# Rotated queries of an attention block transposed by DMA instead of by TensorE, half a group at a time

**Trace summary.** The page is one execution under the profiler, slowest core; times in us unless marked ns, Lnnn a source line. Parts: engine busy times, 40 slices in busy tenths (PEclk is TensorE's granted clock), DMA queues, the critical chain, the costliest instruction groups (busy, mean ns, idle before and its releaser), DMA issues.

```text
span 1959.1 us, 29685 instructions; the slowest of 8 cores (1947.1 to 1959.1 us)
## 1 busy us (share of the span) xinstructions
PE 1855.1 (95%) x9815; PEld 925.3 (47%) x10004; DVE 991.9 (51%) x2054; ACT 976.8 (50%) x1237; POOL 379.9 (19%) x404
## 2 busy tenths in 40 slices
PE   4899899999979999999999999999999899999997
PEld 2456566666534444444444444444444344444443
DVE  4886666666635785555555555555553121030316
ACT  2452788888892244566666666666662000000004
POOL 0000000000000003444444444444443000000000
PEclk8999999999999999999999999999999999999999
DMA  8640251110146435555554444444448644444457
GB/s 209 151 132 6 48 101 23 23 23 23 32 78 152 129 108 98 104 107 110 111 111 89 89 88 87 87 86 87 86 87 179 144 76 78 79 78 76 76 124 273
DMA packets 41541, 188.48 MB, mean 96 GB/s; under 512 B 4753, under 2 KB 5137, under 8 KB 33073
## 3 DMA queue, kind: packets, MB, share of 16 engines
q0 software_dynamic: 30592, 121.71, 36.1%
q1 hardware_dynamic: 10802, 64.87, 9.8%
HBM read 285.13 MB, written 23.07 MB: 157 GB/s over the span
## 4 chain that ended last, share of the span: by engine, by line
PE 78%; DMA 6%; DVE 6%; issue 5%; ACT 5%; DVEq 0%; SPq 0%; ACTq 0%; POOL 0%; POOLq 0%
PE ps L797 38%; PE ps L805 20%; PE ps L711 6%; PE ps L653 4%; PE ps L673 3%; ACT slab L943 3%; PE ps L589 3%; DMA slab<-dsc 2%; PE ps L538 2%; DMA slab<-xb 2%; DMA slab<-wv_p 1%; PE ps L525 1%; DMA slab<-wk_p 1%; ACT ps L951 1%; PE ps L747 1%
## 5 line engine op out<-in xcount | busy, mean ns | idle before, releaser
L797 PE MATMUL ps<-slab 128*128 128x512 bf16 x3403 | 746.5, 379 | 9.5 <-ACT slab L1006 5.8
L797 PEld LDWEIGHTS ps<-slab 128*128 128x128 bf16 x3472 | 339.4, 98 | 416.4 <-issue 7.8
L805 PE MATMUL ps<-slab 128*128 128x512 bf16 x2007 | 444.6, 382 | 10.3 <-DVE slab L1260 7.9
L805 PEld LDWEIGHTS ps<-slab 128*128 128x128 bf16 x2048 | 201.3, 98 | 253.4 <-issue 14.9
L1006 ACT COPY slab<-ps 128x512 f32<-128x512 f32 x310 | 181.0, 585 | 255.9 <-PE ps L797 255.7
L943 ACT ACTIVATE slab<-ps 128x1024 bf16<-128x1024 f32 (+1 forms) x288 | 272.3, 975 | 33.6 <-PE ps L653 28.6
L869 ACT ACTIVATE lnt<-mv,epsv 128x1 f32<-128x1 f32 x40 | 11.9, 298 | 511.2 <-DVE negm L1438 435.3
L998 ACT ACTIVATE slab<-slab,qt 128x2048 bf16<-128x2048 bf16 x124 | 241.4, 1996 | 20.5 <-DMA slab<-wg_p 19.2
L1260 DVE TENSOR_SCALAR slab<-slab 128x2048 bf16<-128x2048 bf16 x68 | 45.3, 691 | 282.1 <-DMA slab<-wd_p 242.2
L653 PE MATMUL ps<-slab 65*128 65x512 bf16 (+7 forms) x768 | 166.1, 318 | 18.1 <-ACT slab L943 17.5
L1326 DVE TENSOR_TENSOR slab<-ps,slab 128x512 f32<-128x512 f32 x62 | 42.9, 692 | 260.2 <-PE ps L797 254.1
(11 more groups left out here) (115 smaller groups left out, 1645.3 us busy)
## 6 DMA issues: line engine op xcount, KB each, us to landing
slab<-wg_p POOLq DMA_DIRECT2D x64, 512.0 KB, 6.9
slab<-wu_p POOLq DMA_DIRECT2D x64, 512.0 KB, 6.9
slab<-wd_p POOLq DMA_DIRECT2D x64, 512.0 KB, 6.2
slab<-xb SPq DMA_DIRECT2D x16, 1024.0 KB, 6.9
slab<-wq_p POOLq DMA_DIRECT2D x8, 1024.0 KB, 9.6
slab<-wo_p POOLq DMA_DIRECT2D x4, 2048.0 KB, 26.7
slab<-xown SPq DMA_DIRECT2D x8, 1024.0 KB, 8.8
x2scr<-slab SPq DMA_DIRECT2D x8, 1024.0 KB, 6.1
```

The costliest lines, as they stand in the source:

```text
L797: ins = e.matmul(bank(c, chain_bank(n, name)), weight(n, wn)[:, k * 128:(k + 1) * 128], tokens(tn, k), start=(k == 0 and m not in AFTER), ...
L805: return e.matmul(bank(c, DBANK[tt]), hdown(c, ib)[:, tt * 128:(tt + 1) * 128], c.wd[(hq * 16 + i) % DS][:, ic * 512:(ic + 1) * 512], star ...
```

**Old kernel.**

- time, median of 3 runs: 1960.33 us (1958.47 to 1962.35)
- the profiled execution's own time: 1960.84 us
- span of its slowest core: 1959.1 us (cores 1947.1 to 1959.1)
- PE busy: 1855.1 us (95%)
- DVE busy: 991.9 us (51%)
- ACT busy: 976.8 us (50%)
- L653 PE score matmuls, x768: 166.1 us busy
- L673 PE value matmuls, x721: 155.5 us busy
- L589 PE query projection, x1024: 147.5 us busy
- L943 ACT exponentials, x288: 272.3 us busy, 33.6 us idle before them, 28.6 of it for PE's scores

**Reference program.**

```python
# x: [4, 2048, 2048] f32; 32 query heads, 8 key/value heads, head size 64
x = x + layernorm(attn(layernorm(x), wq, wk, wv, wo))
x = x + layernorm(ffn(layernorm(x), gate, gate_scale, up, up_scale, down, down_scale))

def attn(x, wq, wk, wv, wo):
    q = rope((x @ wq).reshape(b, s, 32, 64).transpose(0, 2, 1, 3))
    k = rope((x @ wk).reshape(b, s, 8, 64).transpose(0, 2, 1, 3))
    v = (x @ wv).reshape(b, s, 8, 64).transpose(0, 2, 1, 3)
    # every k and v head serves 4 query heads
    scores = einsum('bhqd,bhkd->bhqk', q, k) / 8, causally masked
    return (softmax(scores) @ v).transpose(0, 2, 1, 3).reshape(b, s, 2048) @ wo
```

**Change tried.** The transposes on TensorE and the copies on VectorE go. SyncE issues, for each half of a group, one DMA transpose from the rotated queries into `qT128`, 128 partitions of the place that `qT` had. For this, `qrot` becomes a buffer of 2 halves x 4 heads x 4 tiles x 128 elements, of which 65 are used, at a place of its own (another one for the last group, since the first lies where the results of heads 24 and up go). Scores wait for the DMA of a half in place of the copies; VectorE's rotation waits for the DMA of the group before in place of the transposes. The loads of `wq`, `wo` and the first feed-forward weights stay where they were; that of `xo[0]` waits for the last DMA transposes.

```diff
-def tr_bank(g, pp):
-    return 4 + pp % 2 if g == 0 else TRBANK[pp]
-def tr_slot(g, pp):
-    return 36 * (g - 1) - QOFF + TRSLOT[pp]
...
+        c.qT128 = [vb((168 + 8 * i) * KB, 4096) for i in range(2)]
...
-        c.qrot = vb(198 * KB, 264 * NP)
+        c.qrot = [vb((144 if g < NG - 1 else 152) * KB, 4096).rearrange("p (f h t r) -> p f h t r", f=2, h=4, t=4)
+                  for g in range(NG)]
...
 def sp_program(c, e):
...
-    e.wait_ge(s.q_mm, 7 * NP)
+    for g in range(NG):
+        if g >= 2:
+            e.wait_ge(s.s_mm, 36 * (g - 1))
+        for hf in range(2):
+            e.wait_ge(s.q_rot, g * 2 + hf + 1)
+            e.dma_start_transpose(out=c.qT128[g % 2][:, hf * 2048:(hf + 1) * 2048].rearrange("p (a t) -> p a t", a=16),
+                                  in_=c.qrot[g][:, hf].rearrange("p h t r -> p (h t r)")).then_inc(s.q_in[hf], 16)
+    for hf in range(2):
+        e.wait_ge(s.q_in[hf], 16 * NG)
     e.dma_start(out=c.xo[0], in_=c.xown[0:128, :]).then_inc(s.xo_in[0], 16)
...
 def q_mms(g, p, lo, hi):
...
-                if p == 7:
-                    e.wait_ge(s.q_ev, g * 4 + 1)
-                elif g > 1 and p in (0, 2, 3):
-                    e.wait_ge(s.q_ev, (g - 1) * 4 + (2, 0, 3, 4)[p])
...
-    def q_trs(g, pp):
-        e.wait_ge(s.q_rot, g * 2 + pp // 2 + 1)
...
-        for pl in range(2):
-            for hh in range(4):
-                q0 = (2 * pp + pl) * 264 + hh * 66
-                ins = e.transpose(b[:, hh * 256 + pl * 128:hh * 256 + (pl + 1) * 128],
-                                  c.qrot[:, q0:q0 + 65], c.eye_b[:])
-        ins.then_inc(s.q_tr, 1)
...
-    q_trs(0, 0)
-    q_trs(0, 1)
     def scores(i):
...
         if st == 0:
-            e.wait_ge(s.q_ev, g * 4 + 2)
+            e.wait_ge(s.q_in[0], 16 * (g + 1))
         if st == 2:
-            e.wait_ge(s.q_ev, g * 4 + 4)
+            e.wait_ge(s.q_in[1], 16 * (g + 1))
...
             for cc, q0, n, off in STEPS[st][b]:
+                at = (q0 // 512) * 2048 + (h % 4) * 512 + q0 % 512
                 ins = e.matmul(bank(c, 2 * (i % 2) + b)[:, off:off + n],
                                c.kT[:, g * 2048 + cc * 128:g * 2048 + (cc + 1) * 128],
-                               c.qT[g % 2][:, (h % 4) * 1024 + q0:(h % 4) * 1024 + q0 + n],
+                               c.qT[g % 2][:, at:at + n],
...
     def q_rope(g, p):
         e.wait_ge(s.q_mm, g * NP + p + 1)
-        if g >= 1:
-            e.wait_ge(s.q_tr, (g - 1) * 4 + p // 2 + 1)
-        dst = c.qrot[:, p * 264:(p + 1) * 264].rearrange("p (h r) -> p h r", h=4)[:, :, 0:64]
+        if g == 0 and p % 4 == 0:
+            e.wait_ge(s.xt_tr, NX - 1 + p // 4)
+        elif g == NG - 1 and p == 0:
+            e.wait_ge(s.q_mm, (NG - 1) * NP)
+        elif 1 <= g < NG - 1 and p % 4 == 0:
+            e.wait_ge(s.q_in[p // 4], 16 * g)
+        dst = c.qrot[g][:, p // 4, :, p % 4, 0:64]
...
-    def q_ev(g, pp):
-        e.wait_ge(s.q_tr, g * 4 + pp + 1)
-        if g >= 2:
-            e.wait_ge(s.s_mm, 36 * (g - 1))
-        e.tensor_copy(out=c.qT[g % 2].rearrange("p (h q) -> p h q", h=4)[:, :, pp * 256:(pp + 1) * 256],
-                      in_=bank(c, tr_bank(g, pp), parts=65).bitcast(BF16).rearrange("p (h q) -> p h q", h=4)
-                      ).then_inc(s.q_ev, 1)
...
     def att(h, ch):
...
+        if h == 24 and ch == 0:
+            for hf in range(2):
+                e.wait_ge(s.q_in[hf], 16 * (NG - 1))
```

More of the change, by code:

```diff
@@ L34 @@
 QSTART = [0, 4, 9, 13, 18, 22, 27, 31]
-TRSLOT = [29, 34, 43, 47]
-TRBANK = [7, 6, 6, 7]
 BOUND = 8
@@ L122 @@
 eye_rdy ln_mv ln_rstd ln_done xt_tr xt_ev k_mm v_mm k_rd k_rot v_ev kt_tr kt_ev
-kn_rdy kn_t kn_diag kn_b q_mm q_rd q2_rdy c_rdy q_rot q_tr q_ev
+kn_rdy kn_t kn_diag kn_b q_mm q_rd q2_rdy c_rdy q_rot
 s_mm exp_done mask_done pv_mm den_rdy att_done
@@ L129 @@
 self_dve self_act self_pool""".split()
-GROUPS = [("x_in", XS), ("wk_in", 4), ("wq_in", 2), ("xo_in", 2), ("x2_st", 2),
+GROUPS = [("x_in", XS), ("wk_in", 4), ("wq_in", 2), ("q_in", 2), ("xo_in", 2), ("x2_st", 2),
           ("x2_in", NP), ("wc_in", 2), ("w_in", WB),
@@ L682, in pe_program @@
             scores(i)
-        if i == -QOFF + 6:
-            q_trs(0, 2)
-            q_trs(0, 3)
         if i >= LAG:
@@ L688, in pe_program @@
         for g in range(1, NG):
-            for pp in range(4):
-                if i == tr_slot(g, pp):
-                    q_trs(g, pp)
             for p in range(NP):
@@ L700, in l3_tr @@
         if p == 0:
-            e.wait_ge(s.q_ev, NG * 4)
+            e.wait_ge(s.q_rd, NG * NP)
         else:
@@ L1156, in q_bound @@
         e.wait_ge(s.c_rdy, g * 2 + hf + 1)
-        dst = c.qrot[:, hf * 1056:(hf + 1) * 1056].rearrange("p (a r) -> p a r", r=66)[:, :, 64]
-        e.tensor_scalar(out=dst, in0=c.cg[:], scalar1=-1.0, scalar2=None, op0=OP.mult).then_inc(s.q_rot, 1)
-    def q_ev(g, pp):
-        e.wait_ge(s.q_tr, g * 4 + pp + 1)
-        if g >= 2:
-            e.wait_ge(s.s_mm, 36 * (g - 1))
-        e.tensor_copy(out=c.qT[g % 2].rearrange("p (h q) -> p h q", h=4)[:, :, pp * 256:(pp + 1) * 256],
-                      in_=bank(c, tr_bank(g, pp), parts=65).bitcast(BF16).rearrange("p (h q) -> p h q", h=4)
-                      ).then_inc(s.q_ev, 1)
+        dst = c.qrot[g][:, hf].rearrange("p h t r -> p t h r")[:, :, :, 64]
+        e.tensor_scalar(out=dst, in0=c.cg.rearrange("p (t h) -> p t h", t=4), scalar1=-1.0, scalar2=None, op0=OP.mult).then_inc(s.q_rot, 1)
     for t in range(NK):
@@ L1202, in dve_program @@
     q_bound(0, 1)
-    q_ev(0, 0)
-    q_ev(0, 1)
     def masks(i):
@@ L1232, in dve_program @@
                 att(h, ch)
-        if i == -QOFF + 7:
-            q_ev(0, 2)
-            q_ev(0, 3)
         for g in range(1, NG):
-            for pp in range(4):
-                if i == tr_slot(g, pp) + 1:
-                    q_ev(g, pp)
             for hf in range(2):
```

**Effect.** The edit cost 1.2% of the run time.

| | before | after |
|---|---|---|
| time, median | 1959.57 us (1958.47 to 1962.35) | 1987.62 us (1984.29 to 1994.22) |
| span of the slowest core | 1959.1 us | 1988.2 us |
| median of the eight cores' spans | 1952.0 us | 1979.5 us |
| mean granted clock, die 0 / die 1 | 0.991 / 0.991 | 0.981 / 0.984 |

The change makes the kernel slower: the medians are 28.1 us apart, and the ratio is 1.0115, with a 95% interval of 1.0061 to 1.0169. All of the loss arises in attention. On the profiled cores the output projection begins at 625.6 us and not at 592.1, 33.5 us later; the rest of the span is no longer than before (1362.6 us against 1367.0).

A forecast was written before the change was run, and what follows sets the result against it. The prediction took TensorE and ScalarE to share the limit in attention (39.66 and 37.87 of 42 us busy); 9 us saved less 1 us for two second halves gave 8 us, so 1952 us, range 1940 to 1974.

The forecast's parts named there:

- 9 us for the seven interleaved groups: Attention: removing PE's transposes, 14.6 us of them in the seven groups interleaved with attention, saves 9 us.
- 60%: Interleaved groups: share of PE's 14.6 us of transposes counted as saved, since steps already waiting for exponentials give nothing.
- its term of nothing: Group 0's second half: by DMA at 203 to 208 us, paid by 2 us of transposes and 2.5 us idle; net zero.
- the term for the two second halves beside the wo loads: Second halves of groups 1 and 7, in slices with DMA at 9 tenths: 1 us charged for both.
- the slack of 12 to 14 us: Attention: halves are wanted 9 to 11 steps after their bound is written, at about 1.3 us a step; most transposes hidden.
- the forecast's sum: Whole change: 9 us saved less 1 us for the second halves of groups 1 and 7, 8 us gained.
- The way to slower that the prediction named: Attention: transposes take 20 us or more or starve behind wo loads, second halves stall PE about 5 us each; near 1985 us.

**Why the prediction was wrong: a transpose beside a big load waits for its packets, not for its bytes.**

The main cause: the DMA transpose of a half is 2048 packets of 256 bytes, 128 turns on each of 16 DMA engines, and the loads of the output projection's weights (wo) travel in packets of one row, 16 KB. While both queues have work, the transpose gets one packet for one packet of the load (196 against 197 in 18 us), so it stands nearly still until the load is through, and lands after 31.8 us where 5.0 is the median. Two of sixteen transposes met wo loads, those of the second halves of groups 1 and 7, and PE stood still for 17.38 and 16.77 us for them. Cutting the load's rows into packets of 1 KB, at the same bytes, left the pace at one for one (1663 against 1674 packets in 12 us), and brought the slowest landing to 22.8 us and all of PE's waits for transposes from 37.1 to 17.7 us, although the loads themselves became no shorter. Keeping the loads clear of all transposes made the slowest landing 7.1 us, and the kernel 1951.72 us, 0.9929 (0.9896 to 0.9962) of before; without the executions in which one pair of cores came late, 9.3 us or 0.5% faster than before. The Trainium skill, "DMA: Bandwidth & Descriptors", section "Queues, rings and completion order", says that each DMA engine goes round between its queues packet by packet. The counts of these traces agree.

Point by point:

- That PE and ScalarE share the limit in attention, and that PE's 65 ns transposes would give back only a part, was right. Forecast was 9 us for the seven interleaved groups; between 300 and 520 us the changed kernel did 166 steps where it had done 162, 1.2 us a group, or 8.3 us for seven. That PE's saving would count for 60% was an estimate without a row behind it, and its closeness is in part luck.
- That a DMA transpose takes 4 to 10 us, and is hidden where nothing stands in its way, was right: the median is 5.0 us, and of the 14 halves of groups 1 to 7 only two made PE wait.
- That group 0's second half would not be hidden, but come out about even, was right to within a microsecond: PE waited 2.98 us for it, and the third step began at 206.25 us and not at 205.39. The forecast had read 204.52 us for the latter, which is the start of the second step's scores; its term of nothing doesn't change by that.
- The step that failed is the term for the two second halves beside the wo loads. It was put at 1 us for both, although the DMA view of the kernel before had the engines at nine tenths in just those slices, and 26.7 us for such a load to land. It measured 34.15 us of waiting. The transpose of group 1's second half was issued 14.6 us ahead of the wait for it, about the slack of 12 to 14 us that was forecast, so what failed is the landing, 31.8 us and not 4 to 10. The forecast gives no working for its 1 us. Engines shared by bytes would have been near it, since half of the rate only doubles 5 us; they are shared by packets, of 256 bytes against 16 KB, and the sizes of the packets stand in no term of it.
- With the wait came a second cost that the sum had no term for: TensorE, which had stood still for 17 us, was granted 0.50 of its clock, the 1.2 GHz level, for the next 6.3 us of full work. At half speed that is about 3 us for each collision, worked out from these two numbers. With both, the forecast's sum would have been 9 - 34 - 2 x 3, a loss of 31 us. The two medians of the time differ by 28.1 us, the cores' spans by 27.5 us in the median, and the ratio of 1.0115 is a loss of 23 us. The 34 us are those of the core that waited longest (37.1 us in all); the core with the least waited 28.3 us in all.
- The way to slower that the prediction named was a transpose that takes 20 us or starves behind the wo loads. The starving was right, but not that each second half stalls by 5 us: it is two by 17 us, and those of the other groups from 1 on by nothing. That its time, near 1985 us, was met by 1987.62 us is luck: eight stalls of 5 us come to about as much as two of 17 us and the low clock behind them.

A slow DMA transpose as such is ruled out: with the wo loads clear of it, the rest of the change is a gain, near the 8 us that the forecast had added up. That later wo loads are themselves the gain is not borne out: in the kernel with TensorE's transposes, held until a step count, they gave 0.9992 (0.9941 to 1.0042). Why the first packet of the transpose moved only 4 to 5 us after its issue beside a load is open. How the gain of 1.2 us a group divides between PE's transposes and VectorE's copies was not tried.

**What to carry to other kernels.**

Before a small-packet DMA goes onto the critical path, list the big-packet loads that may be in flight at the time, and multiply: turns of the small one on an engine by the time of one packet of the other, up to the end of the load. Here an engine moved about 12 packets of 16 KB in 18 us (197 on 16 engines), 1.5 us for each, so 128 turns would have taken some 190 us by this estimate, and the load's end came first. If that exceeds the slack, make the load wait for the small transfer's landing, rather than cut its packets, and look at both sides of the buffer: a transpose that no score waits for yet can still hold up the engine that is to refill its source, as it did for 6.8 us when the loads were delayed by a step count. A stall of PE can cost more than its length: here 17 us were followed by 6.3 us at a granted clock of 0.50.

**What the runs showed of the hardware.**

- A transpose of 128 x 2048 bf16 from SBUF to SBUF, 512 KB, lands in 4.2 us at best and, clear of the wo loads, in 4.4 to 4.9 us in the median of a core and 7.1 us at worst.
- A queue with 16 KB packets and one with 256-byte packets shared the engines by packets, 197 to 196 in 18 us, and so by bytes as 2.97 MB to 0.05 MB. With 1 KB packets on the first queue it was 1674 to 1663 in 12 us.
- The packets of the first pair of loads moved over 28.8 us at 1 KB, beside the transpose, and over 25.9 us at 16 KB, before most of the transpose.
- In two profiled executions cores 4 and 5 came to attention some 20 us later than the other six. PE on core 4 was busy throughout from 100 to 190 us, at a granted clock of 0.81 where core 6 had 1.00. Why this pair got the lower clock isn't shown.
- After 17.4 us almost without work the granted clock was 0.50 for 6.3 us in which PE was busy throughout, and then 1.00 again.
